# Softmax times values in two attention stages: probabilities as the stationary operand, products as rows

## The edit

The products swap their operands: stationary are now the transposed probabilities of a head (92 x 92), moving are the values of that head with the column of ones (17 columns). The result comes out as rows, at the same places of the bank from which VectorE read the turned products before. The turning (`back`), ScalarE's copy into `pvT` and the pipeline step for them are left out, and the transposed outputs of a chunk move from the step with g = 3 to the one with g = 2. Both attentions use these functions. The rest of the diff only drops `r` and `pvT` from tuples.

```diff
 def steps():
-    for k in range(NGROUP + 3):
-        yield (k, *(k - n if 0 <= k - n < NGROUP else None for n in range(4)))
+    for k in range(NGROUP + 2):
+        yield (k, *(k - n if 0 <= k - n < NGROUP else None for n in range(3)))
...
 def at_step(k):
...
             u if g == 2 and inside else None,
-            u - 1 if g == 3 and inside and u > 0 else None,
+            u - 1 if g == 2 and inside and u > 0 else None,
             u - 1 if g == 3 and inside and 0 < u < NCHUNK - 1 else None)
...
                 yield ("PV", p)
             if k > 0 and v is not None:
                 yield ("v", v)
-            if r is not None:
-                yield ("PR", r)
...
             v1 = view(w2a, 5120, G, H0, VW, parts=T)
-            pvT = view(act, 5888, 2, CH)
...
                     pb = slots.take(pe, unit, ("PT", k, 0), ("PT", k, 1))
                     for n in sorted(range(H0), key=head_of):
                         hd = head_of(n)
-                        last = pe.matmul(pb[hd % 4 * VW:hd % 4 * VW + VW, 0, hd // 4 * T:(hd // 4 + 1) * T],
-                                         v1[:, k % G, hd, :], pT[:, k % 2, n, :], start=True, stop=True)
+                        last = pe.matmul(pb[0:T, 0, hd * VW:hd * VW + D0 + 1], pT[:, k % 2, n, :],
+                                         v1[:, k % G, hd, 0:D0 + 1], start=True, stop=True)
                     done(last, unit)
 
-                def back(k):
-
-                    pb = slots.take(pe, ("PR", k), ("PV", k))
-                    for n in range(H0 // 4):
-                        last = pe.transpose(pb[0:T, 0, n * P:(n + 1) * P], pvT[:, k % 2, n * T:(n + 1) * T],
-                                            ident[:, :])
-                    done(last, ("PR", k))
-
                 def outputs_T(u):
-                    pb = slots.take(pe, ("oT", u), *(("PR", G * u + g) for g in range(G)))
+                    pb = slots.take(pe, ("oT", u), *(("PV", G * u + g) for g in range(G)))
...
-                    if r_ is not None:
-                        back(r_)
...
-                    if p_v is not None:
-                        pb = slots.filled(sc, ("PV", p_v))
-                        free(sc.copy(pvT[:, p_v % 2, :], pb[:, 0, 0:CH]), ("PV", p_v))
...
                 def rows_out(k):
-                    pb = slots.filled(v, ("PR", k))
+                    pb = slots.filled(v, ("PV", k))
                     o = pb[0:T, 0, 0:H0 * VW].rearrange("p (h d) -> p h d", h=H0)
...
-                                         bc(rec[:, k % 2], T, H0, D0), ALU.mult), ("PR", k))
+                                         bc(rec[:, k % 2], T, H0, D0), ALU.mult), ("PV", k))
...
-                    if r_ is not None:
-                        rows_out(r_)
+                    if p_v is not None:
+                        rows_out(p_v)
```

More of the change, by code:

```diff
@@ L98, in attn @@
     def attn(n_qk, late=()):
-        for k, s, t, p, r in steps():
+        for k, s, t, p in steps():
             qk, v, x, o, y = at_step(k)
@@ L602, in attn_views @@
             rec = view(act, 13904, 2, H0, parts=T)
-            return v1, pvT, p_, pT, o_, oT, mx, rec
+            return v1, p_, pT, o_, oT, mx, rec
         aq, ak, ar = view(act, 0, 2, CH), view(act, 736, 2, G, 2, T), view(act, 2208, 4, CH)
@@ L874, in attention @@
             def attention(layer, nb, w_qk, w_v, w_o):
-                v1, pvT, p_, pT, o_, oT, mx, rec = attn_views(layer)
+                v1, p_, pT, o_, oT, mx, rec = attn_views(layer)
                 def queries_keys(u):
@@ L967, in projected @@
                     done(rows_by_w(pb, oT, w_o), ("y", u))
-                for k, s_, t_, p_v, r_ in steps():
+                for k, s_, t_, p_v in steps():
                     qk, v_, x, o, y = at_step(k)
```

## The program it belongs to

```python
# attention 0
q = jnp.concatenate([q, r], axis=-1)
k = jnp.concatenate([k, r], axis=-1)
scale = 1.0 / math.sqrt(Dh + Dr)
scores = jnp.einsum('bqhd,bkhd->bhqk', q * scale, k)
attn = jax.nn.softmax(scores, axis=-1)
out = jnp.einsum('bhqk,bkhd->bqhd', attn, v).reshape(B, S, H * Dh)
return out @ Wo + bo
# attention 3
att = jnp.einsum('bhqd,bhkd->bhqk', q, k) * (1.0 / HEAD_DIM)
att = jnp.where(causal[None, None], att, -jnp.inf)
att = jax.nn.softmax(att, axis=-1)
y = jnp.einsum('bhqk,bhkd->bqhd', att, v)
y = y.transpose(0, 2, 1, 3).reshape(Bq, Tq, Cq)
return y @ W_proj.T + b_proj
```

## Where the time went without the edit

| what | value |
|---|---|
| median of 3 runs | 1268.48 us (1268.34 to 1268.94) |
| profiled execution | 1270.01 us |
| its span | 1268.0 us |
| TensorE matmul, weight load | busy 1096.1 us (86%), 875.4 us (69%) |
| VectorE, ScalarE, GpSimd | busy 713.8 us (56%), 417.3 us (33%), 209.8 us (17%) |
| chain that ended last | PE 60%, DVE 24%, ACT 6%, issue 4%, POOL 4% |

### One profiled run, no edit

The page is one execution under the profiler, slowest core; times in us unless marked ns, Lnnn a source line. Parts: engine busy times, 40 slices in busy tenths (PEclk is TensorE's granted clock), DMA queues, the critical chain, the costliest instruction groups (busy, mean ns, idle before and its releaser), DMA issues.

```text
span 1268.0 us, 22188 instructions
## 1 busy us (share of the span) xinstructions
PE 1096.1 (86%) x9310; PEld 875.4 (69%) x9310; DVE 713.8 (56%) x1414; ACT 417.3 (33%) x678; POOL 209.8 (17%) x186
## 2 busy tenths in 40 slices
PE   6899989898999999999999997997899940999980
PEld 4788866676565597887868776775677740888870
DVE  6778767778666533354453599886788650011002
ACT  3566642773222332230403311111666510111110
POOL 1101122113211100000000124443101016000006
PEclk7899999899999999999999999998899955999995
DMA  8100041000000000000000010000000004977723
GB/s 283 42 2 2 2 163 43 1 1 2 1 1 1 1 1 2 1 2 1 2 1 1 2 42 1 1 1 1 2 2 2 2 1 140 367 289 293 293 83 96
DMA packets 19580, 68.70 MB, mean 54 GB/s; under 512 B 5221, under 2 KB 12006, under 8 KB 13858
## 3 DMA queue, kind: packets, MB, share of 16 engines
q1 hardware_dynamic: 14994, 61.86, 13.1%
q0 software_dynamic: 4496, 5.54, 1.4%
HBM read 59.36 MB, written 8.00 MB: 53 GB/s over the span
## 4 chain that ended last, share of the span: by engine, by line
PE 60%; DVE 24%; ACT 6%; issue 4%; POOL 4%; DMA 2%; SPq 0%; DVEq 0%; POOLq 0%; ACTq 0%
PE ps L849 11%; PE ps L1294 6%; PE ps L1386 6%; PE ps L1393 6%; PE ps L839 4%; PE ps L1279 4%; PE ps L1129 3%; PE ps L1243 2%; PE ps L1256 2%; DVE work L1927 2%; PE ps L933 2%; PE ps L1266 2%; DVE work L1926 2%; PE ps L887 2%; DVE stats L1799 2%
## 5 line engine op out<-in xcount | busy, mean ns | idle before, releaser
L700 POOL TENSOR_TENSOR var_eps<-moments,c_eps 92x4 f32<-92x4 f32 x31 | 8.0, 259 | 673.9 <-DVE mean L1806 673.8
L1294 PE MATMUL ps<-work,w2a 128*128 128x368 f32 x256 | 80.3, 473 | 3.6 <-issue 3.6
L1747 ACT ACTIVATE work<-ps 128x512 f32<-128x512 f32 x38 | 22.7, 597 | 164.0 <-PE ps L1386 164.0
L1294 PEld LDWEIGHTS ps<-work,w2a 128*128 128x128 f32 x256 | 48.3, 190 | 33.6 <-issue 4.2
L1334 PE MATMUL ps<-wf,work 128*92 128x256 f32 x192 | 51.4, 413 | 10.5 <-DVE h L2295 9.7
L2390 DVE COPY work<-ps 128x256 f32<-128x256 f32 x19 | 8.1, 425 | 91.8 <-PE ps L1377 91.8
L1484 ACT ACTIVATE work<-work 92x736 f32<-92x736 f32 x64 | 52.5, 820 | 20.8 <-DVE work L1927 20.5
L933 PE MATMUL ps<-ident,work 92*92 92x92 f32 x512 | 50.5, 251 | 8.0 <-ACT work L1484 7.1
L933 PEld LDWEIGHTS ps<-ident,work 92*92 92x92 f32 x512 | 43.3, 128 | 17.4 <-ACT work L1484 9.8
L1513 ACT COPY work<-ps 92x736 f32<-92x736 f32 x64 | 46.7, 771 | 23.5 <-PE ps L933 22.8
L1815 DVE TENSOR_TENSOR h<-h,ps 92x1024 f32<-92x1024 f32 x20 | 24.3, 1215 | 51.5 <-PE ps L1306 24.2
(11 more groups left out here) (324 smaller groups left out, 2651.2 us busy)
## 6 DMA issues: line engine op xcount, KB each, us to landing
w2a<-in_W SPq DMA_DIRECT2D x20, 1024.0 KB, 6.9
w<-in_W SPq DMA_DIRECT2D x10, 1024.0 KB, 7.2
wf<-in_W SPq DMA_DIRECT2D x8, 1024.0 KB, 7.4
w2a<-in_w2a SPq DMA_DIRECT2D x1, 4096.0 KB, 12.5
w2a<-in_w SPq DMA_DIRECT2D x2, 1280.0 KB, 5.1
sorted_x<-zrow SPq DMA_DIRECT2D x19, 128.0 KB, 2.2
work<-sorted_x SPq DMA_DIRECT2D x19, 128.0 KB, 7.2
sorted_y<-work POOLq DMA_DIRECT2D x19, 128.0 KB, 5.2
```

The costliest lines, as they stand in the source:

```text
L1294: last = pe.matmul(pb[:, m, 0:CH], wt[:, j, m * P:(m + 1) * P], a2_uv[:, b, j, :], start=(b == 0 and j == 0), stop=(b == 1 and j == 7))
```

## Timing with the edit

Slower: a run takes 6.5% more time than it did.

The changed kernel takes 1351.2 us (median of 4 runs, 1339.3 to 1357.3) against 1268.4 us; the ratio is 1.0645 (95% interval 1.0569 to 1.0721). It is outside the range and about three times the loss that was forecast. The profiled execution took 1339.3 us (span 1337.5 us) and is the fastest of the four; in the other three, the mean granted clock was lower (0.902 to 0.913 against 0.916), so the trace shows a little less of the loss than the median has.

What follows compares the result with a forecast made beforehand. TensorE was taken to bound both attentions: 1.11 us more work a group, 35.5 us over 32 groups, less 6 us of filled idle time and 3 us of shorter tails, gives 26.5 us more, so 1295 us, range 1283 to 1304.

Steps and rivals of the forecast that it cites:

- The cost of the new products: Products in both attentions: 77 ns per weight load at full clock, 2.45 us for 32 records, against 1.34 us removed per group.
- TensorE as the limit: Both attentions: TensorE sets the time, busy 39.43 of 40 us in attention 0 and 48.22 of 50 us in attention 3.
- ScalarE's copy, which the change left out: Copy of the products in both attentions: off the path, with ScalarE busy only 21.21 of 40 and 31.07 of 50 us.
- Clock taken as 1.00: Both attentions: new products priced at full clock, from the granted clock 1.00 seen mid-attention 0 and 3 before the change.
- What was to be taken back: Both attentions: idle time filled and shorter tails return 6 and 3 us of the 35.5 us of added TensorE work.
- TensorE's idle time: Idle time of about 0.6 us in 40 and 1.8 us in 50; longer steps can fill it, about 6 us over both attentions.
- the shorter tails: End of each attention: turning (0.57 us), copy (about 0.5 us) and two hand-overs go, about 1.5 us twice, 3 us.
- The rival, an operand load at half the price and 1261 us: Products: 92-column load costs 38 ns, hidden, 1.22 us a group; saves 4 us plus 3 us tails; faster had chance 0.05.

## Looking back

### Why the prediction was wrong: the products were priced right, the clock was not in the sum

The forecast was 1295 us (1283 to 1304), and 1351 us were measured. Its direction was right; its sum lacked the largest term.

**The cost of the new products: right within 5%.** It was forecast that a stationary operand of 92 x 92 costs one load per record, 77 ns at full clock, and 2.45 us for the 32 records of a group, against 1.34 us for the four-at-a-time products and the turning. The trace has 2.55 us a group, 80 ns a record. The page "TensorE: Matmul & The Clock Gate" of the Trainium skill, section "LDWEIGHTS (loading the stationary operand)", counts a load by its columns divided by 1.2, in ns. By it, 92 columns would take an estimated 77 ns, and at full clock the trace agrees with 80 ns; where the clock had fallen, the 32 records took 4.78 us, 149 ns each. With 96 instead of 17 moving columns the products took 2.59 us, so the load sets their pace and not the moving columns.

**TensorE as the limit: right in attention 0, only nearly in attention 3.** Before the change, 27.5 of the 33.8 us of a chunk of four groups in attention 0 lie on TensorE in the chain that ended last, and 4.6 us on VectorE. In attention 3 it was 14.7 of 30.0 us on TensorE and 13.6 us on VectorE, though TensorE was busy 28.7 us of them. After the change TensorE was the limit in both: when eight of the sixteen heads were computed twice, with 96 columns moved, the products of a group took 1.31 us more and a chunk in attention 3 grew by 5.27 us, all of it. That ScalarE's copy, which the change left out, was worth nothing fits the sums below; no run put it back alone.

**Clock taken as 1.00: the step that failed.** The sum priced all work in both attentions at full clock, as it had been in the middle of both before. After the change the granted clock was 0.87 in attention 0 and 0.82 in attention 3, falling to half again and again while TensorE was busy 118.6 of 120 us. It runs at one of its two levels (1.2 and 2.4 GHz), so a mean of 0.82 is about a third of the time at the lower one. Work on TensorE in those episodes takes up to twice as long: the same 16 transposes took 1.40 and 2.10 us in two steps that follow each other, and the 32 product records 2.55 us at full clock and 4.78 us at half clock. The latter, with the transposes before it, from the chain in attention 3 (start us, us, what); the granted clock from 998.03 to 1005.40 us was 0.50:

```profile
998.03 2.62 PE ps L930 x16
1000.64 4.78 PE ps L942 x32
```

**The main cause is that the granted clock falls when only 17 columns are moved behind each load, and it cost 47 us.** The loads and the number of instructions were kept, and only the moving columns were changed (with 96 columns also the order of the heads). The length is that of the two attentions together, from the first to the last record of the products in the profiled execution; the clock is that of their middle:

| moving columns | clock in attention 0, 3 | length, us | of it at half clock, us | time, us | over before, us |
|---|---|---|---|---|---|
| 17 (the change) | 0.87, 0.82 | 283.4 | 99 | 1351.2 | +82.8 |
| 32 | 0.94, 0.88 | 266.6 | 62 | 1321.9 | +53.8 |
| 96 | 1.00, 1.00 | 242.1 | 0 | 1303.9 | +35.9 |
| kernel before (four heads at once, 92 each) | 1.00, 1.00 | 207.3 | 6 | 1268.4, 1268.1 | 0 |

So of the 83 us, 47 (1351.2 - 1303.9) go with the clock and 36 are TensorE's longer work. The lengths agree: 41 us went with the clock and 35 us with the work, and 99 us at half clock can cost up to 50 us. The page "TensorE: Matmul & The Clock Gate" of the Trainium skill says, in "Part 1: The HAM clock gate", that the clock is set by how busy TensorE was of late. Taken as the busy time of the profile, that does not agree with this case, and the measurement decides: TensorE was busy 98% to 99% of the middle of attention 0 with 17, 32 and 96 columns, and the clock was 0.87, 0.94 and 1.00. Which property of the stream counts (columns, switching in the array, results written) these runs do not tell apart.

**What was to be taken back: too much.** It was forecast that TensorE's idle time would swallow 6 us and the shorter tails give 3 us, so that 26.5 us remain. With the clock held at 1.00 by the 96 moving columns, the time was 35.9 us over before. The period of a chunk shows why: in attention 0 from the start of one chunk's queries and keys (L849 or L846) to that of the next, in attention 3 from the start of one chunk's values (L839 or L836) to that of the next. Before:

```profile
83.73 8.29 PE ps L849 x48
117.49 8.34 PE ps L849 x48
956.48 3.66 PE ps L839 x16
986.49 3.65 PE ps L839 x16
```

With the change and 96 moving columns:

```profile
89.08 8.31 PE ps L846 x48
127.89 8.38 PE ps L846 x48
986.08 3.52 PE ps L836 x16
1020.14 3.52 PE ps L836 x16
```

A chunk grew from 33.76 to 38.81 us in attention 0, 5.05 us, which is four times 2.59 - 1.34 us: nothing was swallowed. In attention 3 it grew from 30.01 to 34.06 us, 4.05 us, so about 1 us a chunk was, 4 us in all. The sum of the eight chunks is 20.2 + 16.2 = 36.4 us, close to the 35.9 us measured. From the forecast, the same comes out as 26.5 us, plus 4.5 us for products of 2.59 instead of 2.45 us, plus the 9 us that were to be taken back, less the 4 us that were. Of the tails only the turning between the last products and the projection is seen to go, 1.23 us in attention 3. TensorE's idle time in a chunk of attention 0 was 0.57 us before and 0.71 us with 96 columns: longer steps elsewhere did not fill it.

**The rival, an operand load at half the price and 1261 us**, was met in no run: at full clock the new products took 80 to 81 ns a record in every trace.

### What to carry to other kernels

Price short matmuls by their loads: here 17 and 96 moving columns behind a load of 92 columns took nearly the same time (2.55 and 2.59 us for 32). Sixteen products of 17 columns were cheaper with the small operand stationary, four heads at a time in column blocks (0.77 us, and 0.57 us to turn the result, against 2.55 us). When a change replaces long moving operands by short ones, the clock is a term of the sum, and TensorE's busy share does not vouch for it; the cheap test is to move more columns behind the same loads and look whether untouched instructions get their old durations back. Idle time of the limiting engine swallows added work only where the work is added, so read the period of a chunk and not the average. A high busy share does not make an engine the only limit either: read the chain of each stage.

### What was not expected of the hardware

In the changed kernel the granted clock was 0.94 from 84.0 to 86.6 us and 0.50 from 86.6 to 90.0 us, and TensorE was busy all of both stretches. Making the 32 records of a group carry 96 instead of 17 columns cost 0.04 us of TensorE time a group and took 47 us off the kernel. Equal runs also spread more where the clock falls: 1339.3 to 1357.3 us with 17 columns, where the run with the highest mean clock (0.916) was the fastest and the one with the lowest (0.902) the slowest, against 1301.5 to 1306.5 us with 96.
